# A graph layer on one core: transposes issued two tiles at a time into three banks, and masks made for three tiles by one operation

**Profile.** One profiled execution on the slowest core, in us unless ns is written; L12 is line 12 of the kernel. 1 busy time (PEld: TensorE's weight loads), 2 busy tenths in 40 slices (PEclk: granted clock), 3 DMA queues, 4 the chain that ended last, 5 costly groups with the idle time before them and its releaser, 6 DMA issues.

```text
span 1519.5 us, 29442 instructions
## 1 busy us (share of the span) xinstructions
PE 1469.5 (97%) x6660; PEld 1171.8 (77%) x6660; DVE 1340.9 (88%) x3199; ACT 909.1 (60%) x1786; POOL 1163.1 (77%) x1220
## 2 busy tenths in 40 slices
PE   4999999988999999999999999999999999999997
PEld 3788888867888787777777777777777877777775
DVE  6999999977888888888888888888888888888885
ACT  3666666655655665665666566556656656656663
POOL 5677777744887888888888887888888788788886
PEclk9999999999999999999999999999999999999999
DMA  5676767784888787878878887877887788788773
GB/s 164 177 187 186 184 183 183 183 277 143 280 293 289 283 286 290 289 281 283 290 283 290 287 289 284 286 282 285 291 289 287 286 288 291 271 293 292 284 272 128
DMA packets 116510, 390.95 MB, mean 257 GB/s; under 512 B 34848, under 2 KB 35268, under 8 KB 116232
## 3 DMA queue, kind: packets, MB, share of 16 engines
q1 hardware_dynamic: 74056, 341.59, 62.7%
q0 software_dynamic: 42432, 49.12, 13.4%
HBM read 341.71 MB, written 128.39 MB: 309 GB/s over the span
## 4 chain that ended last, share of the span: by engine, by line
issue 28%; PE 27%; ACT 21%; DVE 19%; DVEq 3%; DMA 2%; ACTq 0%; POOL 0%; POOLq 0%; SPq 0%
ACT h_hi L630 11%; PE ps_a L1174 6%; PE ps_a L1175 6%; PE ps_a L1177 6%; DVE a_out L1114 6%; ACT n_turn L595 5%; PE ps_h L1210 2%; PE ps_h L1174 2%; PE ps_h L1175 2%; PE ps_h L1177 2%; ACT n_turn L599 2%; ACT n_sum L597 2%; DVE n_small L896 1%; DVE ps_a L900 1%; DMA edge_rows<-a_out 1%
## 5 line engine op out<-in xcount | busy, mean ns | idle before, releaser
L551 POOL TENSOR_TENSOR d_all<-d_all,a_out 128x512 f32<-128x512 f32 x391 | 505.2, 1292 | 157.1 <-ACT a_out L720 139.7
L720 ACT ACTIVATE a_out<-a_out,n_small 128x512 f32<-128x512 f32 x391 | 281.4, 720 | 441.6 <-DVE a_out L1114 441.6
L540 POOL DMA_INDIRECT xe<-edge_rows,node_idx x391 | 398.2, 1018 | 67.5 <-issue 32.7
L1174 PE MATMUL ps_h<-w_hi,h_hi 128*128 128x512 f32 x1044 | 424.1, 406 | 0.0
L1175 PE MATMUL ps_h<-w_lo,h_hi 128*128 128x512 f32 x1044 | 412.7, 395 | 0.0
L934 DVE SCALAR_TENSOR_TENSOR h_lo<-ps_c,h_hi 128x1536 fp32r<-128x1536 f32 x131 | 228.9, 1748 | 68.8 <-ACT h_hi L630 68.8
L1177 PE MATMUL ps_h<-w_hi,h_lo 128*128 128x512 f32 x1044 | 285.8, 395 | 0.0
L1177 PEld LDWEIGHTS ps_h<-w_hi,h_lo 128*128 128x128 f32 x1044 | 195.8, 188 | 48.4
L923 DVE TENSOR_TENSOR ps_c<-x_turned,ps_m 128x1536 f32<-128x1536 f32 x131 | 228.5, 1745 | 2.0 <-issue 2.0
L1175 PEld LDWEIGHTS ps_h<-w_lo,h_hi 128*128 128x128 f32 x1044 | 196.8, 189 | 42.2
L1174 PEld LDWEIGHTS ps_h<-w_hi,h_hi 128*128 128x128 f32 x1044 | 196.7, 188 | 41.1
(11 more groups left out here) (103 smaller groups left out, 1984.5 us busy)
## 6 DMA issues: line engine op xcount, KB each, us to landing
d_all<-x SPq DMA_DIRECT2D x130, 768.0 KB, 4.5
x_turned<-xt SPq DMA_DIRECT2D x130, 768.0 KB
out<-d_all SPq DMA_DIRECT2D x130, 768.0 KB, 3.7
edge_rows<-a_out SPq DMA_DIRECT2D x98, 256.0 KB, 3.8
xe<-edge_rows,node_idx POOLq DMA_INDIRECT x391, 2.8
d_all<-sorted_dst SPq DMA_DIRECT2D x16, 384.0 KB, 4.7
w_rows<-wt SPq DMA_DIRECT2D x2, 1024.0 KB, 7.4
xe<-x,edge_idx POOLq DMA_INDIRECT x92, 5.1
```

Of the source, the lines that this page charges most:

```text
L540: pool.indirect_dma_start(gathered[0:rows, r, :], None, a_dram, bass.IndirectOffsetOnAxis(node_idx[0:rows, (k // U) % 3, k % U:k % U + 1], 0),
L551: nc.gpsimd.tensor_tensor(place, place, y[0:rows, n_place(k), :], ALU.add).then_inc(n_added, 1)
L720: nc.scalar.activation(y[0:rows, n_place(k), :], y[0:rows, n_place(k), :], ACT.Relu, scale=n_small[0:rows, (k // U) % 3, 4, k % U:k % U + ...
L1174: nc.tensor.matmul(ps[0:rows, :], hi[:, c, 0:rows], w_hi[:, w0 + c, :], start=(c == 0), stop=False)
```

**Old kernel.**

| what | value |
|---|---|
| median of three runs | 1519.27 us |
| the profiled execution's own time | 1521.4 us |
| its span | 1519.5 us |
| TensorE matmuls (PE) busy | 1469.5 us, 97% |
| TensorE weight loads (PEld) busy | 1171.8 us, 77% |
| VectorE (DVE) busy | 1340.9 us, 88% |
| ScalarE (ACT) busy | 909.1 us, 60% |
| GpSimd (POOL) busy | 1163.1 us, 77% |
| granted TensorE clock, mean | 0.997 of full |

**Computes.**

```python
# x: 50000 x 512 f32, src and dst: 12500 indices, sorted by dst, w: 512 x 1024
def _L0_gnn_ref(x, w, edge_index):
    src, dst = (edge_index[0], edge_index[1])
    msgs = x[src]
    summed = jax.ops.segment_sum(msgs, dst, num_segments=x.shape[0])
    deg = jax.ops.segment_sum(jnp.ones_like(dst, dtype=x.dtype), dst, num_segments=x.shape[0])
    neighbor_mean = summed / jnp.maximum(deg, 1.0)[:, None]
    message = jnp.concatenate([x, neighbor_mean], axis=-1)
    weighted = jnp.einsum('of,nf->no', w, message)
    return jax.nn.relu(weighted)
h = jnp.maximum(_layernorm(x, axis=-1), 0.0)
x = x + _L0_gnn_ref(h, L0_gnn_w, edge_index)
```

**Patch.** A third PSUM bank takes turned tiles. It is the first bank of `ps_c`, which otherwise the node stage uses. TensorE issues the transposes of tiles k+2 and k+3 together before the product of an even tile k, and none before that of an odd one; a turned tile now waits for the scan of the tile three before it. ScalarE normalises one tile further ahead, in another place of its step. VectorE makes the masks of three tiles (half a body) with one operation of 384 columns, at two of six steps, for the next body; at the start it makes both halves of the first body ahead of the first scan.

```diff
-        goes_on = sb("goes_on", [P, 2, P])
+        goes_on = sb("goes_on", [P, 2, EB // 2 * P])
...
+        ps_t = [ps_h[0], ps_h[1], ps_c[:, :, :].rearrange("p c n -> p (c n)")[:, 0:F]]
...
             e_norm(0, 2)
+            e_norm(0, 3)
             e_sqrt(0, 2)
             def edge_step(it, k):                      # ScalarE
-                e_norm(it, k + 3)
                 if not (is_first(it) and k == 0):
                     e_scale(it, k - 1)
+                if k % 2 == 1:
+                    e_norm(it, k + 4)
                 e_high(it, k + 2)
                 if k % 2 == 1:
                     e_sqrt(it, (k + 5) // 2)
+                else:
+                    e_norm(it, k + 4)
...
-            def e_goes_on(it, k):                      # VectorE
+            def e_goes_on(it, half):
...
-                j = it * EB + k
-                nc.vector.tensor_tensor(goes_on[:, k % 2, :], d_all[:, bass.ds(j * P + 1, P)],
-                                        d_all[:, bass.ds(j * P, P)], ALU.is_equal).then_inc(e_mask, 1)
+                j = (it * EB + half * (EB // 2)) * P
+                nc.vector.tensor_tensor(goes_on[:, half, 0:tiles * P], d_all[:, bass.ds(j + 1, tiles * P)],
+                                        d_all[:, bass.ds(j, tiles * P)], ALU.is_equal).then_inc(e_mask, 1)
...
-                    agg[:, k % 3, c, :], goes_on[:, k % 2, :], ps_h[k % 2][:, c * P:(c + 1) * P],
+                    agg[:, k % 3, c, :], mask, ps_t[k % 3][:, c * P:(c + 1) * P],
...
-            for k in range(2):
-                e_goes_on(0, k)
+            for half in range(2):
+                e_goes_on(0, half)
...
-                    e_goes_on(it, k + 3)               # in every step of VectorE's loop
+                if k % 3 == 1:
+                    e_goes_on(it + 1, k // 3)
...
-                early = is_first(it) and k < 2         # e_turn, TensorE
+                early = is_first(it) and k < 3
...
-                    pe.wait_ge(e_agg, it * EB + (k - 2 + 1))
+                    pe.wait_ge(e_agg, it * EB + (k - 3 + 1))
                 for c in range(FC):
-                    last = nc.tensor.transpose(ps_h[k % 2][:, c * P:(c + 1) * P], he[:, k % 3, c * P:(c + 1) * P], ident[:, :])
+                    last = nc.tensor.transpose(ps_t[k % 3][:, c * P:(c + 1) * P], he[:, k % 3, c * P:(c + 1) * P], ident[:, :])
...
             def edge_step(it, k):                      # TensorE
-                if not (is_first(it) and k == 0):
+                if k % 2 == 0 and not (is_first(it) and k == 0):
                     e_turn(it, k + 2)
+                    e_turn(it, k + 3)
...
                 if is_first(it) and k == 0:
                     e_turn(0, 2)
+                    e_turn(0, 3)
```

More of the change, by code:

```diff
@@ L964, in e_chain_op @@
                 chain_op(n, e_small[:, q, :, :], e_mv[:, q, :, :], e_chain, (it * (EB // 2) + q) * CHAIN)
-            def e_goes_on(it, k):
-                if not e_inside(it, k):
+            def e_goes_on(it, half):
+                tiles = EB // 2
+                if isinstance(it, int):
+                    tiles = min(tiles, TE - it * EB - half * tiles)
+                if tiles <= 0:
                     return
[L970 to L974, removed]
+                if half == 0 and isinstance(it, int) and it < 2:
+                    dve.wait_ge(first_targets, it * 16 + 16)
+                elif half == 0:
                     dve.wait_ge(targets_loaded, (it - 1) * 16)
-                j = it * EB + k
-                nc.vector.tensor_tensor(goes_on[:, k % 2, :], d_all[:, bass.ds(j * P + 1, P)],
-                                        d_all[:, bass.ds(j * P, P)], ALU.is_equal).then_inc(e_mask, 1)
+                j = (it * EB + half * (EB // 2)) * P
+                nc.vector.tensor_tensor(goes_on[:, half, 0:tiles * P], d_all[:, bass.ds(j + 1, tiles * P)],
+                                        d_all[:, bass.ds(j, tiles * P)], ALU.is_equal).then_inc(e_mask, 1)
             def e_scan_waits(it, k):
@@ L993, in e_scan_waits @@
                 dve.wait_ge(e_turned, it * EB + k + 1)
-                dve.wait_ge(e_mask, it * EB + k + 1)
+                dve.wait_ge(e_mask, it * 2 + k // (EB // 2) + 1)
                 if not first:
@@ L1004, in e_scan @@
                 it, k = later((it, k), EB, 0)
+                mask = goes_on[:, k // (EB // 2), k % (EB // 2) * P:(k % (EB // 2) + 1) * P]
                 scanned = nc.vector.tensor_tensor_scan(
-                    agg[:, k % 3, c, :], goes_on[:, k % 2, :], ps_h[k % 2][:, c * P:(c + 1) * P],
+                    agg[:, k % 3, c, :], mask, ps_t[k % 3][:, c * P:(c + 1) * P],
                     0.0 if first else agg[:, (k - 1) % 3, c, P - 1:P], ALU.mult, ALU.add)
@@ L1033, in _ @@
                 e_chain_op(n, 0, 0)
-            dve.wait_ge(first_targets, 16)
-            for k in range(2):
-                e_goes_on(0, k)
+            for half in range(2):
+                e_goes_on(0, half)
             w_low(3)
@@ L1050, in _ @@
                 e_chain_op(n, 0, 1)
-            e_goes_on(0, 2)
             e_low(0, 1)
@@ L1072, in edge_step @@
                         e_chain_op(c + 1, it, (k + 4) // 2)
-                    e_goes_on(it, k + 3)
                     e_chain_op(CHAIN - 1, it, (k + 4) // 2)
+                if k % 3 == 1:
+                    e_goes_on(it + 1, k // 3)
                 e_stats_step(it, k + EB + 1)
```

**Outcome.** The edit hardly moved the run time (+0.48%).

The changed kernel took 1526.33 us, the median of six runs (1525.84 to 1529.86), against 1518.83 us for the kernel before beside it: a ratio of 1.0048, 95% interval 1.0038 to 1.0059, which is 7.3 us slower (5.8 to 9.0). The profiled executions have spans of 1525.0 and 1519.5 us. The profiled execution of before took 1521.4 us, more than any of its timed runs, so the spans understate the difference.

A forecast was written before the change was run, and what follows sets the result against it. The prediction took TensorE, full in the steady edge stage, as the bound, hiding VectorE's gain. Only the ends could move: -0.6 + 0.5 at the start and 0 for the late stalls, about 0, so 1519.0 us, range 1514.5 to 1521.5.

The forecast's parts named there:

- the price of a narrow mask: VectorE, edge stage: six masks at 0.29 us cost 1.74 us a body, against 1.08 for two wide ones, freeing 0.66.
- On an engine that already keeps up, so TensorE hides it: Steady edge stage: VectorE's gain, 0.11 us a tile or 11 us over 98 tiles, doesn't shorten the time.
- Grouping has no switching time to save: TensorE, steady edge stage: no gap around the transposes, so a pair of tiles stays at 6.47 us.
- The start, -0.6 + 0.5 = 0: Start of edge stage: earlier normalised rows for tile 3 save 0.6 us; two wide masks before the first scan add 0.5.
- The late stalls would stay: Late edge stage: two stalls, 6.5 us behind ScalarE's `a_out`, stay, with perhaps 1 us less or more.
- The rival named for slower: ScalarE's new order delays scaling; TensorE waits 0.05 us a tile, 5 us in all, giving 1524 us; slower had chance 0.10.

**Why the prediction was wrong.**

Forecast were 1519.0 us and a range of 1514.5 to 1521.5; 1526.33 us were measured.

**Main cause.** The wide masks made VectorE, which had been 2% faster than TensorE, 1.3% slower than it. A body of six tiles takes TensorE 19.40 us at its own rate. VectorE left to itself takes 19.03 us with six masks of 128 columns, 19.65 us with two of 384, and 18.67 us with none. The first is hidden behind TensorE; the second is not, and 0.25 us in a body come to 3.3 us from tile 10 to tile 88 (the changed kernel's delay against the one before grows from 2.7 to 6.0 us there). With the wide masks alone on the kernel before, the body was 19.65 us again and the kernel 1.0040 times as long; with the masks put back alone in the changed kernel, the pair of tiles fell from 6.55 to 6.47 us and the ratio from 1.0048 to 1.0022. So the wide masks are worth about 3.9 us when they are taken out of the changed kernel and 6.1 us when they are put alone into the one before; the parts overlap, and a split of the 7.3 us to the tenth isn't shown.

**The step that failed** was the price of a narrow mask. The forecast took six times 0.29 us, the length of the record, as what they cost: 1.74 us, against 1.08 for two wide ones, so VectorE was said to gain 0.66 us in a body. The wide ones were sized well (0.98 us measured). The narrow ones cost 0.36 us for all six. In even steps they stood between two dependent small operations, where 0.17 us pass from start to start anyway, and cost 0.08 us each, while a wide one behind the last of these operations cost 0.63. In odd steps there was no such gap, but consecutive records overlap by about 0.08 us, so that a narrow mask cost 0.12 us and three of them no more than the wide one's 0.38. A record's length is not its cost. Some 0.15 us more went at one place in a body, where without a mask in every step a small operation holds up the next; the reason stays open. VectorE lost 0.62 us in a body instead of gaining 0.66.

**"On an engine that already keeps up, so TensorE hides it"** was the right form of argument with the wrong sign put in. VectorE's busy share of 99.23% between 160 and 260 us said that little slack was there; how little was never worked out. Its distances early in the stage (19.03 us a body, where it caught up) against TensorE's 19.40 give 0.37 us, less than the 0.62 that the masks took.

**Grouping has no switching time to save** was right: a free pair still took 6.47 us. What was missed, and put at nothing, is that a group makes the product of an even tile wait for two normalised tiles. That price is paid where normalised rows come late. In the first forty microseconds of the stage, with narrow masks, four waits of 2.8 us in total replaced one of 0.62; late in the stage TensorE waited 2.2 us for such rows, where with single transposes it didn't. Issuing the transposes singly again lowered the ratio from 1.0022 to 1.0006, about 2.4 us, with intervals that overlap a little. In the steady part of the changed kernel the second four transposes of a group also came up to 0.14 us late, but that is VectorE's pace again: with the wide masks and no grouping its body was the same 19.65 us.

**The start, -0.6 + 0.5 = 0:** the forecast took 0.5 us for two wide masks ahead of the first scan and a gain of 0.6 us from earlier normalised rows. From the first transposes to the first product passed 4.62 us instead of 4.09, so the 0.5 had its right size. Of the gain, 0.5 us came at the product of tile 1 (5.78 us behind that of tile 0, before 6.26) and was lost at once, as the next group waited 0.62 us for its rows and two more groups 0.95 and 1.22. Counted from the first transposes, tile 11 was 2.5 us late. With the wide masks alone it was 1.1 us late and with all the rest but the masks 1.5, of which 0.8 stay when the transposes are single; so the parts about add up, by one trace each. Without any mask in the loop it was 2.7 us late, so at the start the loop's masks aren't needed for it.

**The late stalls would stay:** they did; ScalarE's waits for stores were 8.3 us before and 7.5 after, and TensorE, which had waited 6.5 us for ScalarE's scaled products, waited 2.0 us for those and 2.7 for normalised rows. They also vary from execution to execution, and the traces can't say how much of the 7.3 us is theirs.

**The rival named for slower,** ScalarE's new order, which was to make TensorE wait 0.05 us in every tile for the scaling, was not the cause. With that order and the third bank alone the kernel took 1518.65 us, ratio 1.0006 (0.9996 to 1.0016), and a pair 6.467 us. Only at the start does its mechanism show: there TensorE waited twice, 1.0 us in total, for ScalarE to scale a product. That the rival's size, 5 us, came near the measured 7.3 is luck: another engine stood behind it.

**What to carry to other kernels.**

Price an operation by what the starts around it move when it is taken away, not by the length of its record: here a small independent operation between two dependent ones cost 0.08 us, less than a third of its record, and merging several such into one large operation elsewhere cost more than it saved. When two engines both read 99 to 100%, work out the time of one loop body on each, where it runs unhindered (here 19.03 and 19.40 us); the difference is all the slack there is. Grouping work on the engine that sets the pace makes the group wait for its last input; one more tile of lead, as the change gave it, was not enough at the start of the stage.

**What the runs showed of the hardware.**

VectorE's records overlap. A scan's record lasts 0.47 us, yet the next operation starts 0.39 us after it, and a small operation of 2 columns with a record of 0.13 us takes only 0.05 us from the pace between two scans. A dependent small operation started 0.17 us after its predecessor. The Trainium skill, "VectorE: DVE Perf Modes", section "Rules for kernel authors", advises for chained operations: "Minimize op *count*, not sems". The runs differ: four operations fewer in a body, for the same columns, made the body 0.62 us longer. Some 0.4 us of that is the lost gap between dependent operations, where three narrow masks had cost 0.08 us each and the wide one behind it cost 0.63. Where there was no gap, three operations cost no more than one of the same columns, 0.35 against 0.38 us.

A TensorE that reads 100.00% can be 1.3% below its rate: 19.65 against 19.40 us for a body of six tiles, both at a granted clock of 1.00. The starts in the timeline show it, and roughly the count in the windows view (489 against 497, and 499 in another kernel at the full rate); the busy time doesn't.
